# A lighter norm stage: seven of 32 normalized tiles turned by DMA transposes, two token units moved to a later stage

## The diff under test

The odd tiles 17 to 29 are no longer transposed by TensorE and evicted by ScalarE; SyncE turns each by one DMA transpose from `xnb` into `xnT`, after all token loads are issued, and the job K that reads the tile, and the normalization four tiles later (same `xnb` buffer), wait for it to land. Two of the four token units go from the norm stage to the ffn stage. Four of the eight casts of Wq go from ScalarE to GpSimd. The orders of loads, of jobs and of the norm maxima are changed to suit, and the last half tile of the output is stored from SyncE's queue instead of GpSimd's.

```diff
-ORD = [0, 2, 4, 6, 1, 3, 5, 7, 8, 9, 10, 11, 12, 13, 14, 15]
+ORD = [0, 2, 1, 3, 4, 5, 6, 7, 8, 9, 10, 11, 12, 13, 14, 15]
-LOADS = [("x", 0), ("x", 1), ("w", 0), ("w", 1), ("x", 2), ("x", 3), ("w", 2), ("w", 3), ("w", 4), ("w", 5),
-         ("x", 4), ("x", 5), ("w", 6), ("w", 7)] + [("x", p) for p in range(6, 16)]
+LOADS = [("x", 0), ("x", 1), ("w", 0), ("w", 1), ("x", 2), ("x", 3), ("w", 2), ("w", 3), ("x", 4), ("x", 5),
+         ("w", 4), ("w", 5), ("x", 6), ("x", 7), ("w", 6), ("w", 7)] + [("x", p) for p in range(8, 16)]
-JOBS = """T0 T1 K0 C0 C1 W0 T2 Q00 T3 K1 Q01 C2 C3 W1 C4 C5 Q10 Q11 W2 Q20 Q21 T4 T5 K2 C6 Q02 C7 Q12 Q22 W3
-          T6 Q30 T7 Q31 T8 K3 Q03 T9 Q32 Q13 T10 K4 Q23 T11 Q33 T12 K5 T13 T14 K6 K7 T15 K8""".split()
+JOBS = """T0 T1 K0 C0 C1 W0 Q00 T2 T3 K1 Q01 C2 C3 W1 Q10 Q11 T4 T5 K2 W2 Q02 Q20 Q12 Q21 T6 Q22 T7 W3 K3 Q03
+          T8 Q30 Q13 T9 Q31 Q23 T10 K4 Q32 T11 Q33 T12 K5 T13 T14 K6 K7 T15 K8""".split()
-UNITS = [("x", t, 0, D) for t in ORD[:4]]
+UNITS = [("x", t, 0, D) for t in ORD[:2]]
...
-    if _i >= 1 and _i + 3 < 16:
-        UNITS.append(("x", ORD[_i + 3], 0, D))
+    if _i >= 1 and _i + 1 < 16:
+        UNITS.append(("x", ORD[_i + 1], 0, D))
...
+DTILES = [17, 19, 21, 23, 25, 27, 29]
...
             for k in range(KA, KA + 3):
                 load(k)
+            for n, t in enumerate(DTILES):
+                e.wait_ge(s_apply, t + 1)
+                e.dma_start(out=xnT[:, :, t * 128:(t + 1) * 128], in_=xnb[t % 4][:, :], transpose=True).then_inc(d_xt[n], 16)
             for c in range(3, 8):
                 lat_transpose(c)
...
             def apply(t):
-                if t >= 4:
-                    e.wait_ge(s_tr, t - 3)
+                if t - 4 in DTILES:
+                    e.wait_ge(d_xt[DTILES.index(t - 4)], 16)
+                elif t >= 4:
+                    e.wait_ge(s_tr, turned_before(t - 4) + 1)
...
                     normal(p, xr[LOAD_OF[("x", p)] % 7][:, 0, :])
+                if p in (5, 7):
+                    cast(p - 1)
+                    cast(p)
...
-                    e.wait_ge(s_trev, (c0 + cl) // 128)
+                    e.wait_ge(s_trev, turned_before((c0 + cl) // 128))
+                    for n, t in enumerate(DTILES):
+                        if c0 <= t * 128 < c0 + cl:
+                            e.wait_ge(d_xt[n], 16)
...
-            token_unit(2)
+            pair(4)
+            pair(5)
             key_norms(1)
-            pair(4)
+            pair(6)
             query_norms(1)
-            pair(5)
+            pair(7)
+            key_norms(2)
+            pair(8)
             query_norms(2)
-            token_unit(3)
...
```

More of the change, by code:

```diff
@@ L45 @@
 KLAST = [0, 1, 2, 3, 4, 5, 6, 8]
-QGROUPS = [["Q00"], ["Q01", "Q10"], ["Q11", "Q20"], ["Q21", "Q02", "Q12"], ["Q22", "Q30"], ["Q31", "Q03"],
-           ["Q32", "Q13", "Q23"], ["Q33"]]
+QGROUPS = [["Q00"], ["Q01", "Q10"], ["Q11", "Q02", "Q20"], ["Q12", "Q21"], ["Q22", "Q03", "Q30"],
+           ["Q13", "Q31", "Q23"], ["Q32"], ["Q33"]]
 QGROUP_OF = {q: g for g, qs in enumerate(QGROUPS) for q in qs}
-UNITS = [("x", t, 0, D) for t in ORD[:4]]
+UNITS = [("x", t, 0, D) for t in ORD[:2]]
 KA = len(UNITS)
@@ L87, in norms_before, with turned_before @@
     return sum(1 for b in JOBS[:JOBS.index(job)] if b[0] in "KQ")
+DTILES = [17, 19, 21, 23, 25, 27, 29]
+def turned_before(t):
+    return sum(1 for b in range(t) if b not in DTILES)
 def norms_of(job):
@@ L220, in build_program @@
     d_x = sems("d_x", 7)
-    d_xl = sem("d_xl")
+    d_xt = sems("d_xt", len(DTILES))
+    d_xl, d_sl = sem("d_xl"), sem("d_sl")
     d_latn = sems("d_latn", 8)
@@ L288, in load @@
             def load(k):
-                e.wait_ge(s_q, k - 2)
+                if k > 2:
+                    e.wait_ge(s_q, k - 2)
                 e.dma_start(out=win[k % 3][:, 0:UNITS[k][3]], in_=unit_rows(k)).then_inc(d_win[k % 3], 16)
@@ L323, in _ @@
                 load_part(m)
-                if m == 0:
+                if m == 1:
                     e.dma_start(out=win[1][:, :], in_=WkvT2).then_inc(d_wkv, 16)
                     e.dma_start(out=win[2][:, :], in_=Wku).then_inc(d_wku, 16)
-                if m == 10:
+                if m == 13:
                     put(0)
-                if m == 11:
+                if m == 15:
                     put(1)
                     lat_transpose(0)
-                if m == 15:
-                    put(2)
+                if m == 18:
                     lat_transpose(1)
-                if m == 17:
-                    put(3)
-                if m == 20:
+                if m == 21:
                     lat_transpose(2)
+            e.wait_ge(s_wcast, 2)
             for k in range(KA, KA + 3):
                 load(k)
+            for n, t in enumerate(DTILES):
+                e.wait_ge(s_apply, t + 1)
+                e.dma_start(out=xnT[:, :, t * 128:(t + 1) * 128], in_=xnb[t % 4][:, :], transpose=True).then_inc(d_xt[n], 16)
             for c in range(3, 8):
@@ L362, in _ @@
                 put(k)
-                if kind == "h" and c0 == HGR[2][0] and i + 2 < 16:
-                    e.wait_ge(s_gu, 6 * (i + 1))
-                    load_xqT(i + 2)
+                if kind == "h" and c0 == 0 and 1 <= i < 15:
+                    e.wait_ge(s_gu, 6 * i)
+                    load_xqT(i + 1)
+            e.wait_ge(s_out, 17)
+            e.dma_start(out=o_out[ORD[15] * 128:(ORD[15] + 1) * 128, 512:1024], in_=xo[1][:, 512:1024]).then_inc(d_sl, 16)
+            e.wait_ge(d_sl, 16)
         @blk.gpsimd
@@ L413, in apply, with cast @@
                                 op1=ALU.mult).then_inc(s_apply, 1)
+            def cast(h):
+                m = LOAD_OF[("w", h)]
+                e.wait_ge(d_x[m % 7], 16 * (m // 7 + 1))
+                e.wait_ge(s_main, mains_before(f"W{h // 2 - 1}") + 2)
+                e.tensor_scalar(out=Wq_b[:, 2 * (h % 2):2 * (h % 2) + 2, :], in0=xr[m % 7][:, :, :], scalar1=1.0,
+                                scalar2=1.0, op0=ALU.mult, op1=ALU.mult).then_inc(s_cast, 1)
             for p in range(15):
@@ L419, in _ @@
                 if p < KA:
[L420 to L423, removed]
+                    if p == 1:
+                        e.wait_ge(s_wcast, 1)
                     normal(p, xr[LOAD_OF[("x", p)] % 7][:, 0, :])
+                if p in (5, 7):
+                    cast(p - 1)
+                    cast(p)
             for t in (30, 31):
@@ L514, in _ @@
             store(14)
[L515 to L518, removed]
+            e.wait_ge(s_out, 16)
+            e.dma_start(out=o_out[ORD[15] * 128:(ORD[15] + 1) * 128, 0:512], in_=xo[1][:, 0:512]).then_inc(d_st[1], 16)
             e.wait_ge(d_st[0], 128)
-            e.wait_ge(d_st[1], 144)
+            e.wait_ge(d_st[1], 128)
         @blk.tensor
@@ L527, in transposes @@
                 for t in (2 * p, 2 * p + 1):
+                    if t in DTILES:
+                        continue
+                    n = turned_before(t)
                     e.wait_ge(s_apply, t + 1)
-                    if t >= 2:
-                        e.wait_ge(s_trev, t - 1)
+                    if n >= 2:
+                        e.wait_ge(s_trev, n - 1)
                     for c in range(KC):
-                        mm = e.transpose(psT[:, 2 + t % 2, c * 128:(c + 1) * 128],
+                        mm = e.transpose(psT[:, 2 + n % 2, c * 128:(c + 1) * 128],
                                          xnb[t % 4][:, c * 128:(c + 1) * 128], ident[:, :])
@@ L734, in evict_t @@
                 for t in (2 * p, 2 * p + 1):
-                    e.wait_ge(s_tr, t + 1)
+                    if t in DTILES:
+                        continue
+                    n = turned_before(t)
+                    e.wait_ge(s_tr, n + 1)
                     e.activation(out=xnT[:, :, t * 128:(t + 1) * 128],
-                                 in_=psT[:, 2 + t % 2, :].rearrange("p (c n) -> p c n", c=KC),
+                                 in_=psT[:, 2 + n % 2, :].rearrange("p (c n) -> p c n", c=KC),
                                  func=AF.Identity).then_inc(s_trev, 1)
@@ L941, in _ @@
             query_norms(0)
-            token_unit(2)
+            pair(4)
+            pair(5)
             key_norms(1)
-            pair(4)
+            pair(6)
             query_norms(1)
-            pair(5)
+            pair(7)
+            key_norms(2)
+            pair(8)
             query_norms(2)
-            token_unit(3)
-            pair(6)
-            key_norms(2)
-            pair(7)
+            pair(9)
             query_norms(3)
-            pair(8)
-            pair(9)
-            query_norms(4)
             pair(10)
@@ L958, in _ @@
             pair(11)
+            query_norms(4)
+            pair(12)
             query_norms(5)
-            pair(12)
+            pair(13)
             key_norms(4)
-            pair(13)
+            pair(14)
             query_norms(6)
-            pair(14)
-            query_norms(7)
```

(3 more changed lines are left out.)

## What the kernel has to compute

```
xn   = layernorm(x)                                   # x: 4 x 4096 x 1024, f32
q    = xn @ Wq.T            # 8 heads of 256
lat  = xn @ Wkv_down.T      # 64 wide; k = lat @ Wk_up.T, v = lat @ Wv_up.T
out  = softmax(q k.T / 16) v ; attn = out @ Wo.T
ffn  = fp4(silu(fp4(xn) @ fp4(w_gate).T) * (fp4(xn) @ fp4(w_up).T)) @ fp4(w_down).T
y    = x + attn + ffn       # fp4: quantize and dequantize in blocks of 16 values
```

## Baseline

| what | value |
|---|---|
| time, median of 3 runs | 1163.26 us (1162.2 to 1261.46) |
| the profiled execution: its time | 1163.46 us |
| its span on the slowest core | 1161.9 us |
| busy over the span: TensorE / VectorE / ScalarE / GpSimd | 91% / 82% / 61% / 34% |
| 0 to 145 us: ScalarE evictions of transposed tiles (L736) | 32, 31.4 us, mean 1031 ns |
| 0 to 145 us: TensorE transposes (L532) | 256, 21.3 us, mean 241 ns |
| 0 to 145 us: GpSimd normalizations (L411) | 32, 40.1 us, mean 1263 ns |
| 0 to 145 us: VectorE statistics (L899) | 64, 39.5 us, mean 680 ns |
| 0 to 134 us: GpSimd waiting for statistics (L399 for L906) | 51.1 us in 8 waits, longest 16.7 us |
| 0 to 134 us: TensorE's transposes waiting for GpSimd's tiles | 24.1 us in 10 waits, longest 14.9 us |

### One profiled run, no edit

One profiled execution on the slowest core, in us unless ns is written; L12 is line 12 of the kernel. 1 busy time (PEld: TensorE's weight loads), 2 busy tenths in 40 slices (PEclk: granted clock), 3 DMA queues, 4 the chain that ended last, 5 costly groups with the idle time before them and its releaser, 6 DMA issues.

```text
span 1161.9 us, 19300 instructions; the slowest of 8 cores (1157.1 to 1161.9 us)
## 1 busy us (share of the span) xinstructions
PE 1061.0 (91%) x6083; PEld 416.3 (36%) x6083; DVE 957.3 (82%) x1150; ACT 710.1 (61%) x774; POOL 396.2 (34%) x372
## 2 busy tenths in 40 slices
PE   2589799999999999999999979999999999999996
PEld 1344222222222222222222334444444444444442
DVE  5877659999999999988989877888988888887663
ACT  2668699999999999999999622222122222222220
POOL 4337513333333233333333233333333333322222
PEclk9789799999999999999999989999999999999999
DMA  9877494444554555555545442333344344433223
GB/s 282 277 227 225 63 180 119 119 105 97 119 115 103 116 116 119 122 88 106 102 112 112 65 98 60 90 91 95 81 98 92 98 98 98 93 74 72 55 61 98
DMA packets 162435, 131.83 MB, mean 113 GB/s; under 512 B 140704, under 2 KB 140832, under 8 KB 158880
## 3 DMA queue, kind: packets, MB, share of 16 engines
q1 hardware_dynamic: 153408, 104.97, 38.9%
q0 software_dynamic: 8928, 25.63, 9.0%
HBM read 88.76 MB, written 12.71 MB: 87 GB/s over the span
## 4 chain that ended last, share of the span: by engine, by line
PE 65%; DVE 15%; issue 10%; DMA 4%; POOL 4%; ACT 2%; DVEq 0%; SPq 0%; POOLq 0%; ACTq 0%
PE ps L669 13%; PE ps L672 13%; PE ps L642 12%; PE ps L691 11%; PE ps L611 9%; DVE win L865 4%; DVE Mb L868 3%; PE ps L560 3%; DVE bm L840 3%; PE ps L684 2%; DVE win L854 1%; POOL Mb L465 1%; DMA xr<-x_tok 1%; DMA sums_scr<-sraw 1%; DVE rcp L847 1%
## 5 line engine op out<-in xcount | busy, mean ns | idle before, releaser
L804 ACT ACTIVATE P<-ps,negB 128x1024 bf16<-128x1024 f32 x512 | 515.3, 1305 | 5.1 <-DVE negB L990 3.9
L642 PE MATMUL ps<-P,latN 128*64 128x512 bf16 x2048 | 320.2, 393 | 0.9 <-DVE qT L1007 0.5
L611 PE MATMUL ps<-qT,latT 64*128 64x512 bf16 x1024 | 201.9, 382 | 33.4 <-ACT P L804 4.1
L465 POOL TENSOR_TENSOR Mb<-win 128x1024 bf16<-128x1024 f32 (+1 forms) x68 | 125.3, 1843 | 188.6 <-DVE win L854 188.2
L769 ACT ACTIVATE Mb<-win 128x1024 bf16<-128x1024 f32 (+1 forms) x60 | 59.9, 999 | 191.7 <-DVE win L854 191.7
L669 PE MATMUL ps<-WgT,xqT 128*128 128x512 bf16 (+1 forms) x768 | 169.5, 364 | 7.6 <-DVE win L1047 7.4
L868 DVE SCALAR_TENSOR_TENSOR Mb<-Mb,win 128x1024 bf16<-128x1024 bf16 (+1 forms) x132 | 162.6, 1232 | 14.1 <-DVE win L865 0.5
L865 DVE SCALAR_TENSOR_TENSOR win<-Mb,win 128x1024 f32<-128x1024 bf16 (+1 forms) x132 | 157.1, 1190 | 17.6 <-POOL Mb L465 11.6
L672 PE MATMUL ps<-WuT,xqT 128*128 128x512 bf16 (+1 forms) x768 | 169.0, 363 | 0.0
L840 DVE TENSOR_REDUCE bm<-win 128x64 f32<-128x1024 f32 (+1 forms) x132 | 153.9, 1166 | 13.9 <-DMA win<-Wg 4.9
L815 ACT ACTIVATE gs<-ps 128x512 f32<-128x512 f32 x96 | 53.6, 559 | 178.3 <-PE ps L672 165.4
(11 more groups left out here) (84 smaller groups left out, 635.9 us busy)
## 6 DMA issues: line engine op xcount, KB each, us to landing
xr<-x_tok SPq DMA_DIRECT2D x15, 1024.0 KB, 10.2
win<-Wg SPq DMA_DIRECT2D x22, 512.0 KB, 3.8
win<-Wu SPq DMA_DIRECT2D x22, 512.0 KB, 3.7
xr<-Wq SPq DMA_DIRECT2D x8, 1024.0 KB, 13.6
win<-Wd SPq DMA_DIRECT2D x16, 512.0 KB, 4.1
xo<-x_tok POOLq DMA_DIRECT2D x16, 512.0 KB, 5.0
o_out<-xo POOLq DMA_DIRECT2D x15, 512.0 KB, 3.4
win<-x_tok SPq DMA_DIRECT2D x12, 512.0 KB, 4.6
```

Source lines behind the costliest of these rows:

```text
L465: e.tensor_tensor(out=Mb[k % 2][:, 0:cl], in0=win[k % 3][:, 0:cl], in1=win[k % 3][:, 0:cl], op=ALU.mult).then_inc(s_mp, 1)
L611: mm = e.matmul(ps[:, 2 * (ev % 2) + a, :], latT2[r, c * 128:(c + 1) * 128], qT[r, j, qc * 512:(qc + 1) * 512], start=True, stop=True)
L642: mm = e.matmul(ps[64 * a:64 * a + 64, b + n, :], latN[:, w0:w0 + 64], P[(32 * it + c) % 4][:, a * 512:(a + 1) * 512], start=(c == 0), sto ...
L804: e.activation(out=P[g % 4][:, :].rearrange("p (c n) -> p c n", c=2), in_=src, func=AF.Exp, bias=negB[:, j:j + 1], scale=SCALE).then_inc(s ...
```

## Measured

The kernel now needs 1.2% more time.

The changed kernel took 1176.9 us (median, 1174.63 to 1178.36), the kernel before 1162.73 us beside it: a ratio of 1.0121, 95% interval 1.0104 to 1.0137. It is slower by 1.2%, some 14 us.

A forecast was written before the change was run, and what follows sets the result against it. The norm stage was taken as bound by hand-offs (late buffers, casts on ScalarE, a token unit on VectorE), the ffn stage by a fully busy TensorE. Sum: 1163 - 18 + 5 = 1150 us, range 1142 to 1162 us.

The forecast's parts named there:

- The two moved units cost nothing in the ffn stage: Ffn stage: two token units moved there add 0 us, as TensorE is busy 300.00 of 300 us and VectorE 256.47.
- The last store on another queue: Kernel's end: storing the last half tile from another queue gains under 1 us.
- About 18 us earlier: Norm stage: tiles up to 17 come about 18 us earlier, from token units off VectorE and casts off ScalarE.
- I charge 5 us: Norm stage: 5 us given back, for DMA transposes landing in about 3.8 us, four in a row before the last K jobs.
- the 17.8 us that I took off VectorE: Norm stage: two token units of about 8.9 us each removed from VectorE, one and part of the second on the path.
- The rival, DMA transposes as slow as the loads: Norm stage: transposes landing in 13.6 us end the stage at 146 us, the kernel at 1176 us; no separate chance given.

## Afterwards

### Why the prediction was wrong

The main cause: the change moved the load of the ffn stage's transposed token tile (`xqT`) behind the put of the hidden values' first part, in SyncE's order. With that load alone moved ahead of the put, the changed kernel took 1163.22 us instead of 1176.9 us, and TensorE's 13 waits for `xqT`, 12.1 us, were gone. With that late place alone put into the kernel before, it took 1172.52 us instead of 1163.62 us.

- *"The two moved units cost nothing in the ffn stage: TensorE is busy 300.00 of 300 us there, VectorE 256.47."* This is the step that failed: it put the ffn stage's term at nothing on the ground of busy shares, and the load of `xqT` that the change moved stands nowhere in the sum. VectorE did have the time for the units: with the load early and both units in the ffn stage, first to last gate product took 469.6 us on the slowest core, against 471.1 us before. But moving them also shortened the lead of the tokens' quantization from three tiles to one, and with it the diff moved the load from two tiles ahead to one tile ahead, behind a put that waits for hidden values of the running tile. Busy shares showed spare time of an engine; what counted was the length of a ring (gate product, quantization, put, load, next gate product) of 30.8 us in one period read from the trace, where TensorE alone needs 30.24 us. That ring also holds the quantization of a token tile on VectorE, so with the late load the moved units were not free: the periods ahead of the last two tiles took 62.3 to 66.3 us together on the eight cores, 60.5 to 60.7 us with the same late load and all four units in the norm stage, and 60.5 us with the moved units and the load early. The loss was 16.7 us on the slowest core: 12.1 us of waits, and slower products after the two longest of them:

```profile
931.22 2.99 PE L697 MATMUL ps<-WgT,xqT 128*128 128x512 bf16 x8 [2.64 <-DMA xqT<-xq_scr]
```

```profile
930.00:940.00 10.00, 8.78 (x33) 3.68 (x34) 3.72 (x5) 1.65 (x2) 2.14 (x3) 0.83 0.45 102
```

  After a wait of 2.64 us the granted clock was 0.83 in the mean from 930 to 940 us, so part of this stretch ran at 1.2 GHz instead of 2.4 GHz, and eight gate products took 2.99 us instead of 1.89 us; after a wait of 2.53 us they took 3.41 us. On another core products of 1.89 us followed a wait of 3.02 us, so the length of the wait alone does not settle whether the clock falls.
- *"The last store on another queue is worth under 1 us."* Its issue came 2.7 us sooner (0.08 us after the last addition instead of 2.81 us), but GpSimd's drain at the end of the program took 10.5 us instead of 3.1 us, with nothing else left to run. That part alone made the kernel before 3.8 us slower (1167.38 against 1163.58 us).
- *"About 18 us earlier" for the norm stage, "I charge 5 us" for the turns: 13 us net.* The direction was right, the size was not: the first exponential came 4.9 us earlier in the profiles of the slowest cores. Most of the 17.8 us that I took off VectorE came back as waits. Up to 134 us, VectorE's waits for the norm maxima (total us, times, longest), before:

```profile
DVE km L888 <- PE ps L546: 14.2, 6, 4.2
...
DVE qm L893 <- PE ps L552: 5.2, 2, 3.2
```

and after:

```profile
DVE km L919 <- PE ps L571: 20.1, 7, 5.9
DVE qm L924 <- PE ps L577: 15.0, 4, 8.3
```

  That is 15.7 us more. The maxima (of key and query norms) stand between the statistics in VectorE's order, so the statistics could not run ahead of TensorE's jobs, and TensorE did 9.31 us of work between 45 and 60 us in both kernels. This is read from the two traces; no run took those maxima out of the way, and none tells which of the units, casts and orders gave the 4.9 us.
- *The rival, DMA transposes as slow as the loads, with 1176 us.* Its time was met and its mechanism was not. That the kernel took 1176.9 us is a coincidence with it. One transpose of seven landed late, after 12.51 us, as I expected for the first one; the median was 2.8 us. With all seven undone the last core to start its attention stage started within 1 us of where it did with them (129.1 against 129.9 us). So the headline of the change moved the norm stage's end little either way, and the 5 us I charged for it were not there.

From the forecast gain of 13 us to the measured loss of 14.9 us of span on the slowest cores are 27.9 us: 16.7 us in the ffn stage's gate products, 8.1 us in the norm stage and 3.1 us after the last gate product.

With the load moved ahead and the last store back on GpSimd, the rest of the change made the kernel faster, 1157.82 against 1163.58 us: what was left of the forecast gain was about 6 us, hidden behind two losses of some 14 and 5 us.

### What to carry to other kernels

A loop at "100% TensorE" says nothing about a load whose place in an in-order queue the change moves: write down when the load is issued within the period, behind which wait, and when its data is needed. If work on an engine is taken away, look at what stands next in its order; if that waits for another engine, the time turns into a wait. And read the end of the span separately from the loop: a drain of 10.5 us after the last store is in no chain of waits.

### What the runs showed of the hardware that was not expected

GpSimd's drain at the close of the program took exactly 3,086 ns on all cores where GpSimd issued both halves of the last store, and exactly 10,517 ns on all cores where SyncE issued the second half, in all seven kernels measured here. Why is not known. In the kernel before, GpSimd was also held 2.75 us between the two stores with nothing to wait for that the profile shows. The Trainium skill ("VectorE: DVE Perf Modes", section "The DRAIN you can't avoid") names two kinds of drain, the flush behind each VectorE operation and the runtime's own at a program's start and end, about 12 ns on all five engines. GpSimd's drain at the close of this program's block, 3,086 or 10,517 ns, fits neither.
